# A compressed-interaction tower on one core: seven of ten chunks emptied by ScalarE, an fp32 first layer, G's operand filled by DMA

### What does this kernel compute?

```python
x = e                                              # x0 = e
for k in (k0, k1, k2):                             # (128,40,40), (128,128,40), (128,128,40)
    x = jnp.einsum('bhd,bmd,ohm->bod', x, x0, k)
    outputs.append(jnp.sum(x, axis=-1))
z = jnp.concatenate(outputs, axis=1)               # 512 x 384
h = jnp.concatenate([z, dense_ctx], axis=1)        # 512 x 400
h = jnp.maximum(h @ W_top1 + b_top1, 0.0)
h = jnp.maximum(h @ W_top2 + b_top2, 0.0)
y = h @ W_top3
```

### Which lines change?

- `OWNER` gives ScalarE seven chunks of a tile and VectorE three. Of the seven partial sums VectorE adds 1024 columns twice in `early` (behind chunk 8) and merges 512, 512, 256 and 128 columns in the next tile (behind chunk 0).
- The first layer is seven plain fp32 matmuls; its splits (`ph`, `pl`, `w0hi`, `w0lo`) are gone.
- `diag` holds a whole group of four tiles. Eight DMAs a group copy the 16 x 160 blocks of `xtok` into it; GpSimd only gathers, all ten fields of a group in a row.
- In the tail the context's matmuls start as banks come free, the last `G` lies between those of `z0`, and the first eight `m` of the third layer are fp32, without a split.

```diff
-OWNER = "ADAADAADAD"
+OWNER = "AADAADAADA"
-PLACE = (0, 1, 2, 4, 5, 3)
-EARLY_AT = 7
+PLACE = (0, 1, 2, 4, 5, 3, 6)
+EARLY_AT, EARLY = 8, 2
-NS = 3
+N4 = 2
-MERGE_AT = 1
+MERGE_AT = 0
...
-        diag = [sb(f"diag{i}", [P, MH, SB]) for i in range(2)]
+        diag = sb("diag", [P, TPG, SB, MH])
...
+            def blocks(u, slot):
+                g = u * GPB + slot
+                sp.wait_ge(s_xtok, g + 1)
+                sp.wait_ge(s_G, TPG * g + 2)
+                for b in range(SB):
+                    rows = slice(b * D, (b + 1) * D)
+                    sp.dma_start(diag[rows, :, b, 0:M], xtok[slot % 2][rows, :, :]).then_inc(s_diag, 16)
+
             def spread(u, slot):
...
                 for c in range(NC0):
                     n, buf, _ = chunk(u, slot, c)
+                    if slot >= 0 and c == NR:
+                        blocks(u, slot)
                     if slot >= 0 or c >= NR:
                         sp.wait_ge(s_l0, n - NR + 1)
                     sp.dma_start(pairs[buf][0:PR, :], rows(KC * c, 1)).then_inc(s_roll[buf], 16)
...
             def body(u, last):                                   # GpSimd
-                for tile in range(GPB * TPG):
-                    slot, j = tile // TPG, tile % TPG
-                    T = u * (GPB * TPG) + tile
-                    gathers = not last or slot < GPB - 2
-                    if gathers and j == 0:
-                        pool.wait_ge(s_prod, NC0 * (u * GPB + slot + 1))
-                        take_rows(u * GPB + slot + 2, slot % 2)
-                    pool.wait_ge(s_xtok, u * GPB + slot + 1)
-                    pool.wait_ge(s_G, T + 1)
-                    nc.gpsimd.tensor_tensor(
-                        diag[tile % 2][:, 0:M, :],
-                        xtok[slot % 2][:, j, :].unsqueeze(2).to_broadcast([P, M, SB]),
-                        mask[:, :].unsqueeze(1).to_broadcast([P, M, SB]), ALU.mult).then_inc(s_diag, 1)
-                    if gathers and j < GATHER_TILES:
-                        gather(slot % 2, range(-(-GF * j // GATHER_TILES), -(-GF * (j + 1) // GATHER_TILES)))
+                for slot in range(GPB - 2 * last):
+                    pool.wait_ge(s_prod, NC0 * (u * GPB + slot + 1))
+                    take_rows(u * GPB + slot + 2, slot % 2)
+                    gather(slot % 2, range(GF))
...
             def early(T, par):                                   # VectorE
+                t = sums[par]
                 dve.wait_ge(s_yA, NA * (T + 1) + 5)
-                nc.vector.tensor_tensor(sums[par][:, BANK:3 * BANK], sums[par][:, BANK:3 * BANK],
-                                        sums[par][:, 4 * BANK:6 * BANK], ALU.add).then_inc(s_early, 1)
+                nc.vector.tensor_tensor(t[:, BANK:3 * BANK], t[:, BANK:3 * BANK], t[:, 4 * BANK:6 * BANK],
+                                        ALU.add).then_inc(s_early, 1)
+                dve.wait_ge(s_yA, NA * (T + 1) + 6)
+                dve.wait_ge(s_chain, STT * (T + 2))
+                dve.wait_ge(s_early, EARLY * (T + 1) + 1)
+                nc.vector.tensor_tensor(t[:, 0:2 * BANK], t[:, 0:2 * BANK], t[:, 2 * BANK:4 * BANK],
+                                        ALU.add).then_inc(s_early, 1)
             def merge(T, par):
                 t = sums[par]
-                dve.wait_ge(s_chain, STT * (T + 2))
+                dve.wait_ge(s_early, EARLY * (T + 2))
+                nc.vector.tensor_tensor(t[:, 0:BANK], t[:, 0:BANK], t[:, BANK:2 * BANK],
+                                        ALU.add).then_inc(s_merge, 1)
                 dve.wait_ge(s_yA, NA * (T + 2))
-                dve.wait_ge(s_early, T + 2)
-                nc.vector.tensor_tensor(t[:, 0:2 * BANK], t[:, 0:2 * BANK], t[:, 2 * BANK:4 * BANK],
+                dve.wait_ge(s_merge, MERGE * (T + 2) + 1)
+                nc.vector.tensor_tensor(t[:, 0:BANK], t[:, 0:BANK], t[:, 6 * BANK:7 * BANK],
                                         ALU.add).then_inc(s_merge, 1)
-                for k in range(1, MERGE):
-                    n = 2 * BANK >> k
+                for k in range(2, MERGE):
+                    n = BANK >> k - 1
...
                     n, buf, _ = chunk(u, slot, c)                # TensorE, first layer
-                    if c < NS:
-                        k, h, _ = split(u, slot, c)
-                        pe.wait_ge(s_pl, k + 1)
-                        w, hi, lo = slice(c * O, (c + 1) * O), pairs_hi[h][0:PR, :], pairs_lo[buf][0:PR, :]
-                        nc.tensor.matmul(X1[:, :], w0hi[:, w], lo, start=(c == 0), stop=False)
-                        nc.tensor.matmul(X1[:, :], w0hi[:, w], hi, start=False, stop=False)
-                        nc.tensor.matmul(X1[:, :], w0lo[:, w], hi, start=False,
-                                         stop=(c == NC0 - 1)).then_inc(s_l0, 1)
-                    else:
-                        pe.wait_ge(s_prod, n + 1)
-                        nc.tensor.matmul(X1[:, :], w0[:, (c - NS) * O:(c - NS + 1) * O], pairs[buf][0:PR, :],
-                                         start=False, stop=(c == NC0 - 1)).then_inc(s_l0, 1)
+                    pe.wait_ge(s_prod, n + 1)
+                    nc.tensor.matmul(X1[:, :], w0[:, c * O:(c + 1) * O], pairs[buf][0:PR, :],
+                                     start=(c == 0), stop=(c == NC0 - 1)).then_inc(s_l0, 1)
-            def make_G(T, buf):
+            def make_G(T, buf, g, j):
                 pe.wait_ge(s_merge, MERGE * (T + 3))
-                pe.wait_ge(s_diag, T + 2)
+                pe.wait_ge(s_diag, 16 * SB * (g + 1) + 1)
...
             pe.wait_ge(s_mlp, 8 * 16)                            # the tail
-            pe.wait_ge(s_chain, STT * (NTILES + 1))
-            pe.wait_ge(s_yA, NA * (NTILES + 1))
             pe.wait_ge(s_x1free, NG)
             for i in range(H1 // P):
-                o = slice(i * P, (i + 1) * P)
-                nc.tensor.matmul(Y[i][:, :], w1s[0][:, o], z0[:, :], start=True, stop=False)
-                nc.tensor.matmul(Y[i][:, :], w1cs[:, o], ctxs[:, :], start=False, stop=False)
+                first_bank(i)
+                nc.tensor.matmul(Y[i][:, :], w1cs[:, i * P:(i + 1) * P], ctxs[:, :], start=True, stop=False)
+            for i in range(H1 // P):
+                if i == H1 // P // 2:
+                    make_G(NTILES - 1, (NTILES - 1) % 2, NG - 1, TPG - 1)
+                nc.tensor.matmul(Y[i][:, :], w1s[0][:, i * P:(i + 1) * P], z0[:, :], start=False, stop=False)
             pe.wait_ge(s_Gout, NTILES + 2)
+            pe.wait_ge(s_k2, 16)
+            for m in range(N4 * MB):
+                nc.tensor.matmul(X1[:, :], k2s[:, m, :], G[:, m, SB:], start=(m == 0), stop=False)
```

More of the change, by code:

```diff
@@ L47 @@
 ROLLS = M + KC * NC0 - 1
-NH = 3
 NR = 4
@@ L68 @@
 XTOK_AT, PROD_AT, PROD_APART, L0_LAG = 14, 6, 3.6, 7
-SPLIT_LAG = {"ph": 2, "pl": 4}
 X1_LAG = {"x1hi": 1, "x1lo": 2, "z0": 3}
-GATHER_TILES = 3
-MERGE_AT = 1
+MERGE_AT = 0
 G_AT = 9
@@ L82, in position @@
     kind, c = step[:-1], int(step[-1])
-    if kind in ("l0_", "prod"):
-        return int(PROD_AT + PROD_APART * c) + (L0_LAG if kind == "l0_" else 0)
-    return int(PROD_AT + PROD_APART * c) + SPLIT_LAG[kind]
+    return int(PROD_AT + PROD_APART * c) + (L0_LAG if kind == "l0_" else 0)
 def prep_steps():
     names = ["xtok"]
-    for kind, n in (("prod", NC0), ("ph", NS), ("pl", NS), ("l0_", NC0)):
-        names += [f"{kind}{c}" for c in range(n)]
+    for kind in ("prod", "l0_"):
+        names += [f"{kind}{c}" for c in range(NC0)]
     names += X1_LAG
@@ L106, in chunk @@
     return GPB * NC0 * u + k, k % NR, GPB * NC0 // NR * u + k // NR
[L109 to L115, removed]
 def build(nc, ids, first_row, table, k0a, k0b, k1, k2, ctxT, w1, w1c, b1, w2, b2, w3, ident_in, mask_in,
@@ L146, in build @@
         base = sb("base", [P, GF], i32)
+        settled = sb("settled", [P, 1], i32)
         rows_now = [sb(f"rows_now{i}", [P, GF], i32) for i in range(2)]
@@ L150, in build @@
         pairs = [sb(f"pairs{i}", [P, GROUP]) for i in range(NR)]
-        pairs_lo = [over(f"pairs{i}", f"pairs_lo{i}", [P, GROUP], f32r) for i in range(NR)]
-        pairs_hi = [sb(f"pairs_hi{i}", [P, GROUP], f32r) for i in range(NH)]
         x1hi = [sb(f"x1hi{i}", [P, GROUP], f32r) for i in range(2)]
@@ L166, in build @@
         k2s = sb("k2s", [P, M, O])
-        w0hi = sb("w0hi", [PR, NS * O], f32r)
-        w0lo = sb("w0lo", [PR, NS * O], f32r)
-        w0 = sb("w0", [PR, max(NC0 - NS, 1) * O])
+        w0 = sb("w0", [PR, NC0 * O])
         ident = sb("ident", [P, P])
@@ L178, in build @@
         k1raw = over("G", "k1raw", [P, NCH, BANK])
-        w0a, w0b, w0s = (over("G", f"w0{n}", [PR, NC0 * O], skip=4 * (NCH * BANK + i * NC0 * O))
-                         for i, n in enumerate(("a", "b", "s")))
+        w0a, w0b = (over("G", f"w0{n}", [PR, NC0 * O], skip=4 * (NCH * BANK + i * NC0 * O))
+                    for i, n in enumerate(("a", "b")))
         w1s = pairs
@@ L187, in build @@
```

(124 more changed lines are left out.)

### What did one profiled run look like?

The page is one execution under the profiler, slowest core; times in us unless marked ns, Lnnn a source line. Parts: engine busy times, 40 slices in busy tenths (PEclk is TensorE's granted clock), DMA queues, the critical chain, the costliest instruction groups (busy, mean ns, idle before and its releaser), DMA issues.

```text
span 757.0 us, 12101 instructions
## 1 busy us (share of the span) xinstructions
PE 663.1 (88%) x2558; PEld 471.8 (62%) x2558; DVE 669.6 (88%) x1607; ACT 531.2 (70%) x1753; POOL 279.2 (37%) x250
## 2 busy tenths in 40 slices
PE   0389999898989898999889898989898989997998
PEld 0256666666657676766666676767676666673483
DVE  2579999999899999999899999999999999999291
ACT  1266878786677778786778677777768686786293
POOL 6453444545343536353343535353636311010000
PEclk9999999999999999999999999999999999996699
DMA  6421222121213031211212121213021214100000
GB/s 199 113 77 47 68 48 69 43 73 43 75 29 86 17 87 29 57 45 48 70 43 73 42 74 29 86 29 87 16 71 41 56 49 178 46 1 28 0 1 1
DMA packets 56675, 43.04 MB, mean 57 GB/s; under 512 B 37008, under 2 KB 40336, under 8 KB 56353
## 3 DMA queue, kind: packets, MB, share of 16 engines
q1 hardware_dynamic: 51488, 41.08, 17.8%
q0 software_dynamic: 5120, 1.32, 1.7%
HBM read 40.41 MB, written 1.97 MB: 56 GB/s over the span
## 4 chain that ended last, share of the span: by engine, by line
PE 55%; DVE 27%; issue 10%; ACT 3%; DMA 2%; DVEq 2%; POOL 1%; SPq 1%; ACTq 0%
PE Y L608 11%; PE Y L610 11%; PE Y L609 11%; DVE sums L520 11%; PE X L575 7%; DVE sums L476 5%; DVE sums L481 5%; PE GB L582 3%; DVE pairs_lo L453 3%; ACT sums L401 2%; DVE sums L467 2%; PE X L569 2%; PE X L636 1%; PE X L634 1%; PE X L635 1%
## 5 line engine op out<-in xcount | busy, mean ns | idle before, releaser
L401 ACT ACTIVATE sums<-Y,xtok 128x128 f32<-128x128 f32 x1536 | 423.3, 381 | 116.4 <-PE Y L610 115.7
L608 PE MATMUL Y<-k1lo,x1hi 128*128 128x512 f32 x640 | 298.6, 467 | 23.5 <-DVE sums L520 21.5
L520 DVE SCALAR_TENSOR_TENSOR sums<-Y,xtok,sums 128x128 f32<-128x128 f32 x1024 | 285.4, 341 | 12.8 <-ACT sums L401 8.0
L610 PE MATMUL Y<-k1hi,x1lo 128*128 128x512 f32 x640 | 252.8, 395 | 0.0
L609 PE MATMUL Y<-k1hi,x1hi 128*128 128x512 f32 x640 | 252.4, 394 | 0.0
L336 POOL TENSOR_TENSOR diag<-xtok,mask 128x320 f32<-128x320 f32 x64 | 82.5, 1289 | 345.6 <-PE GB L582 345.4
L307 POOL DMA_INDIRECT x0g<-in_table,rows_now x160 | 192.0, 1200 | 42.2 <-issue 38.4
L608 PEld LDWEIGHTS Y<-k1lo,x1hi 128*128 128x128 f32 x640 | 120.2, 188 | 81.8 <-DVE sums L520 44.5
L609 PEld LDWEIGHTS Y<-k1hi,x1hi 128*128 128x128 f32 x640 | 120.6, 188 | 41.0 <-issue 14.4
L610 PEld LDWEIGHTS Y<-k1hi,x1lo 128*128 128x128 f32 x640 | 120.3, 188 | 29.5
L446 DVE TENSOR_TENSOR pairs<-pairs,A 120x512 f32<-120x512 f32 x112 | 76.2, 680 | 7.0 <-DMA pairs<-scratch 7.0
(11 more groups left out here) (74 smaller groups left out, 365.5 us busy)
## 6 DMA issues: line engine op xcount, KB each, us to landing
pairs<-scratch SPq DMA_DIRECT2D x112, 240.0 KB
A<-scratch SPq DMA_DIRECT2D x16, 240.0 KB
k1raw<-in_k SPq DMA_DIRECT2D x1, 2560.0 KB, 10.7
x0g<-in_table,rows_now POOLq DMA_INDIRECT x160
k2s<-in_k SPq DMA_DIRECT2D x1, 2560.0 KB, 8.8
scratch<-x0g SPq DMA_DIRECT2D x96, 20.0 KB, 1.7
pairs<-in_w SPq DMA_DIRECT2D x3, 256.0 KB, 2.8
w2s<-in_w SPq DMA_DIRECT2D x1, 512.0 KB, 4.0
```

The lines of the kernel that those rows point to most:

```text
L401: ins = nc.scalar.activation(sums[tile % 2][:, k * O:(k + 1) * O], Y[(NCH * tile + c) % YB][:, i * O:(i + 1) * O], ACT.Copy, scale=xtok[sl ...
L520: nc.vector.scalar_tensor_tensor(out=chain[tile % 2][:, i * O:(i + 1) * O], in0=Y[(NCH * tile + c) % YB][:, i * O:(i + 1) * O], scalar=xto ...
L608: nc.tensor.matmul(y, hi[:, tok], k1lo[:, cols], start=True, stop=False)
L610: nc.tensor.matmul(y, lo[:, tok], k1hi[:, cols], start=False, stop=True).then_inc(s_y, 1)
```

### How fast was the old version?

| | before |
|---|---|
| median of 3 runs, us | 759.55 (759.42 to 760.4) |
| profiled execution, us | 758.94 |
| its span on the core, us | 757.0 |
| mean granted TensorE clock, share of full speed | 0.984 |
| TensorE busy, us | 663.1 (88%) |
| VectorE busy, us | 669.6 (88%) |
| ScalarE busy, us | 531.2 (70%) |
| GpSimd busy, us | 279.2 (37%) |
| DMA moved | 43.04 MB, mean 57 GB/s |

### What happened to the run time?

The kernel now needs 6.4% less time.

The change makes the kernel faster: 712.21 us (706.3 to 713.44, 4 runs) against 759.48 us (759.21 to 760.4), ratio 0.936 with a 95% interval of 0.931 to 0.941. Runs of one kernel differ here mainly by TensorE's granted clock: the fastest run of the changed kernel (706.3 us) had a mean clock of 1.0, and two later runs of the kernel before, at 0.993 and 0.995 instead of the usual 0.984, took 750.8 and 751.0 us. In the profiled run of the kernel before, the clock was at half from about 688.2 to 712.1 us, in the tail; in that of the changed kernel from 39.3 to 46.1, from 203.1 to 206.5 and from 657.1 to 660.5 us, so only the last stretch lies in its tail.

A forecast was written before the change was run, and what follows sets the result against it. VectorE was taken to bound the loop before, TensorE after. Savings of 37 us in 15 groups, 2 in the last group, 6 in the tail and 1 at the start, about 46 us, gave 714 us, range 699 to 737.

The forecast's parts named there:

- VectorE sets the pace before: Loop of the kernel before: VectorE bounds it, busy 181 of 190 us, against TensorE 173 and ScalarE 143.
- Net relief of VectorE 3.8 us a group: Loop: 4.5 us of scaled additions and 2.0 of subtractions leave VectorE, 2.7 come back; it then needs 35.0 us a group.
- the term for the chunk that moves to ScalarE: Loop, per group: 16 scaled additions leave VectorE, 4.5 us; four added 512-wide additions give back 2.7 us.
- The two halves of the relief: VectorE's work per group: the seventh chunk on ScalarE and the removed split give about equal parts.
- The wait for the split operands: First layer in the loop: TensorE waits for split operands, 31.3 us before; the prediction's sum does not list it.
- TensorE's floor of 36.9 us and a group of 38.2: Loop after the change: TensorE bounds with 36.9 us a group; three engines this close make it 38.2 us.
- 15 groups save 37 us: Loop: groups of 38.2 us instead of 40.7 save 37 us over 15 groups.
- The last group saves 2 us: The last group, which prepares nothing, becomes 2 us shorter.
- Tail 6 us: Tail: context matmuls fill TensorE's 4.46 us idle before the last G, a fifth of the third layer needs no split; 6 us saved.
- Start 1 us: Start of the kernel: 1 us more is saved.
- The diagonal's DMAs land in time: Loop: DMAs asked for near position 10 of 40, first read at 19, should land; otherwise TensorE stands some 5 us a group.

### Why was the prediction right about the time, and where its steps were off?

The forecast was 714 us, the measured time 712.2 us. The main cause of the gain is the fp32 first layer: with only the split of its first three matmuls put back the kernel took 737.9 us, 25.7 us more. It acts mostly through VectorE, from which it takes three subtractions a group: three such subtractions that nobody waited for, added to the changed kernel, cost 20.0 us by themselves. The rest is the chain product, split, subtraction, for which TensorE waited; kept with almost no VectorE work in it, it cost 12.7 us, and the two overlap. With the split and the old division of the chunks (six for ScalarE, four for VectorE) both put back the kernel took 747.4 us; the 11.8 us from there to the 759.2 us of the kernel before are about what the new tail gains.

- **VectorE sets the pace before: right.** It was busy 95% of the loop (181 of 190 us), and 94 to 96% in every variant but the one whose subtraction was cut to 16 columns. Time followed its work: 38.8 us of work gave groups of 40.7, 36.7 gave 38.3.
- **Net relief of VectorE 3.8 us a group: too large, 2.9 measured (38.8 to 35.9).** The step that failed is the term for the chunk that moves to ScalarE, 4.5 us less 2.7. The subtractions' 2.0 us came out, but moving the chunk took only 0.8 us off VectorE's busy time instead of 1.8. Durations of single instructions were added as if they stood end to end. In the timeline four scaled additions take 1.12 us but are followed after 1.04, while two 512-wide sums that depend on each other start 0.72 apart for 0.69 of work. Counted so, the 16 additions of a group free 4.2 us and the four sums cost 2.8; the other 0.6 us is overlap that the remaining VectorE instructions of the group lose.
- **The two halves of the relief were taken as equals: wrong.** With six chunks for ScalarE and four for VectorE again, and the fp32 layer kept, the kernel took 714.0 us, 1.8 us more than the changed one and within its noise. Where the split is still there, the move of the chunk is worth 9.5 us (747.4 to 737.9). With the split gone TensorE is busy 36.8 us of a group of 38.1, so little was left for it to give.
- **The wait for the split operands had no term.** The sum priced the subtractions by VectorE's work alone; the chain with almost none of that work still cost 12.7 us.
- **TensorE's floor of 36.9 us and a group of 38.2: right.** 36.8 us busy and 38.1 were measured. An fp32 matmul of 512 columns was priced at 0.87 us against 0.23 for a split one, 3.7 times; in the changed kernel's tail eight of them take 0.86 us each (662.22 to 669.08). The Trainium skill, FP8 and Floating Point Precision, TensorE Precision Notes, states that true fp32 takes four passes through the array; the trace's 3.7 is near that. Seven at 0.87 instead of nine at 0.23 and four at 0.87 cost TensorE only 0.5 us a group.
- **15 groups save 37 us: 34.9.** Within a loop body the distance between two copies of `xtok`, one a group, went from 40.45 to 37.95 us, the 2.5 us that were forecast (the count of instructions in a window, 40.7 and 38.1, is a little too high in both). What is missing lies where the loop returns to its start, for which the sum had no term: the two returns cost 2.9 us together before and 5.5 after.
- **The last group saves 2 us: it lost 1.7.** Without preparation a tile took 8.72 us (chunk 7 of one tile to chunk 7 of the next) instead of 8.53. TensorE stood 0.89 us before chunk 7, whose bank VectorE empties at chunk 2: behind chunk 8, VectorE now adds up all seven partial sums before it comes to chunk 2. It is a loop of dependences, not a full engine, and the sum of work did not see it. With the old division of the chunks and its order of sums put back, the last group took 36.1 us again, instead of 38.0.
- **Tail 6 us: 12.1.** The filled gap was named, the length of the half clock was not sized. With the old tail put back, half clock lasted some 24 us in the profiled run, with 2.0 us for an fp32 matmul; with the new tail it lasted about 3.5 us. With the old tail the kernel took 722.3 us median, 10.1 us more, but 712.2 us in the one run whose clock stayed up, 5.9 us above the changed kernel's run with the clock up. The parts of the new tail were put back together, so which of them shortens the half clock stays open.
- **Start 1 us: 0.1.** The first second-layer matmul came at 41.8 us instead of 41.9; the first group's products wait for rolled rows from DRAM (10.1 us in the first 49 us), which the change does not touch.
- **The diagonal's DMAs land in time: right.** Their median is 1.8 us and no engine waits for `diag`. With the old division of the chunks and the split both back, the DMAs and the new tail kept, the group was that of before (40.7 us).

That forecast and result lie so close rests on errors that cancelled: 2.1 us too much in the loop, 3.7 in the last group and 0.9 at the start, 6.1 too little in the tail. With 45.4 us of gain summed in the profiled run against 46 forecast, that is luck in part.

### What carries over to other kernels?

When two engines stand within 5% of each other, a relief buys at most the move to the next engine's floor, and a second one on top of it little: here the same move of a chunk bought 9.5 us with the split in place and 1.8 without. Price each part of a change with the others in place. Take an engine's relief from start-to-start distances in the timeline: here independent scaled additions overlapped and dependent sums did not. Look for the loop that runs through banks and merges: it can lengthen a tile though no engine is full.

### What did the hardware show that was not expected?

TensorE's clock can stay at half although the engine is working. With the old tail put back it idled 4.76 us, and then ran without a gap from 656.3 us on at half of full speed (1.2 of 2.4 GHz), through the last `G`, the matmuls of `z0` and of the 16-row context in turn, and the next four fp32 matmuls; the clock rose 0.2 us before the split matmuls of the third layer began, in the kernel before 0.9 us before them. The Trainium skill, TensorE: Matmul & The Clock Gate, Part 1, says that "the default state is throttled, and activity releases the throttle". The fall after the idle time agrees with it; 23 us of back-to-back matmuls that did not release it do not, and the measurement decides. In the changed tail the clock fell with no idle time before it but 3.7 us of context matmuls of 16 rows, and rose again after some 3.5 us. What tells the two apart was not tried.

The return of the loop to its start costs the changed kernel more: there the distance between two `xtok` copies is 41.6 us (170.82 to 212.44) the first time and 39.8 the second, instead of 37.96 within a body, while the kernel before had 41.96 (177.67 to 219.63) and 41.9 instead of 40.43. VectorE stands there without a wait that the profile shows (3.9 us in two returns), and TensorE behind it. What it waits for stays open. The two returns of the changed kernel differ by the clock, which fell to half in the first (203.1 to 206.5 us) and not in the second (window; then busy us and instructions of PE, PEld, DVE, ACT, POOL; granted clock, DMA share, GB/s):

```profile
200.00:205.00 5.00, 3.15 (x10) 2.22 (x10) 4.01 (x12) 3.95 (x15) 0.00 (x0) 0.81 0.01 2
205.00:215.00 10.00, 10.00 (x40) 7.37 (x39) 9.43 (x21) 7.33 (x27) 0.00 (x0) 0.92 0.13 27
...
350.00:360.00 10.00, 7.62 (x31) 5.23 (x30) 7.74 (x18) 7.37 (x28) 2.71 (x3) 1.00 0.03 7
```

With the old tail put back, whose loop is the same, it was the other way round: the first return cost 1.8 us and the second 3.5, with half clock from 355.1 to 358.5 us. So some 1.8 us of the longer return go with the clock of that run.
